# A transformer block on one core: the pooled product as one stacked 96-row matmul, the update scaled in PSUM, and every engine's work list in a new order

## The chip, the cores and the metric

The kernel runs on one core of a Trainium2 chip. The metric is device time in microseconds: 753.0 us is the median of three runs of the kernel before (752.73 to 753.54). The engines are called as the profile calls them: PE (TensorE matmul), PEld (its weight load), DVE (VectorE), ACT (ScalarE), POOL (GpSimd) and SP (SyncE, which here issues the DMAs).

## The reference, cut to what matters

For each of 16 batch entries with 256 positions and 256 features, an adaptive layer norm, an attention and a feed-forward part follow each other:

```python
mod = (silu(c) @ wmod).reshape(16, 6, 1, 256)            # sa, ca, ga, sb, cb, gb
h = layernorm(x) * (1 + ca) + sa
q_sem, k_sem, q_geo, k_geo, v = projections of h          # 16 query heads, 4 key heads; rope on the geo halves
pool(a) = 2 means over 64 positions each (first 128), then the last 128 positions as they are
scores = (q_sem @ k_sem2 + q_geo @ k_geo2) / sqrt(32) * exp(logit_scale), masked by k_pos <= pos
x = x + ga * ((softmax(scores) @ v2) @ Wo)
h = layernorm(x) * (1 + cb) + sb
probs = softmax(h @ w_router); top 4 of 128 experts       # 8 mixing weights per token come of them
basis = silu(h @ w_gate) * (h @ w_up)                     # 8 x 128
x = x + gb * (mix(basis) @ w_down + shared expert)
```

Each query row sees 130 keys: 2 pooled ones and 128 plain ones. The first 128 positions of an entry see almost nothing of this, so the kernel computes their update from three rows per entry ahead of the loop; the attention proper is done for the last 128 positions only.

## The kernel before, in words

A body stands for one batch entry b. It holds the attention of entry b, the projections of entry b+1, and feed-forward work of the tiles m0 = 2b-3, m1 = 2b-2 and m2 = 2b-1 (a tile is 128 positions; an entry has two). All products are made of three fp32r matmuls (`mm3`: high by high, high by low, low by high), but the product of the pooled probabilities, `ppT` (32 rows: 2 pooled keys by 16 heads), with the pooled values, `vwb` (32 by 256), which is one fp32 matmul (L725). `opening` is body 0, then come body 1, a loop over bodies 2 to 14, and bodies 15, 16 and 17, in which ever more parts fall away.

Nothing plans the work: each engine has its own program, written out by hand as a list of steps (`body` of PE, DVE, ACT and POOL), and steps of different engines meet in semaphores. An engine that waits holds everything behind it in its list. The steps that matter below:

- `scores(b, g)`: a mask matmul (L687) and three more into one of three PSUM banks. From g = 3 on it waits for `exps(b, g-3)` of ACT, and that for `maxima(b, g-3)` of DVE.
- `project(b+1)`, `keys_T`, `queries_T`: projections and their transposes; POOL's `keys_and_queries` adds the rotated halves ahead of the transposes.
- `normalise(b, t)` on POOL: scales the probabilities (L456) and the pooled ones (L454).
- `f_norm(n)` (DVE, with `ln2` on POOL), `f_features(n)` (PE transposes, L739), `f_logits`, `f_top4`, `f_coefficients`, `f_coefT(n)` (PE, L777), `f_weights(n)` (PE, L781, then DVE), `f_chunk(n, u, k)` with k = 0 to 4 (PE: six matmuls of 512 columns; then a tanh on ACT and three products on DVE), `f_inner_T`, `f_down`, `f_add(n)` (DVE, L1647 and L1649).
- `f_coefT(n)` waits for `x_done`, that is for `f_add(n-2)`, as both use one PSUM bank.
- `pooled_T(b)` (L718), `project_out(b)` (L725 and 24 matmuls), `add_attention(b)` (DVE, L1562 and L1564), after which `maxima(b+1, 0)` stands.

## Time and profile before

| What | us |
|---|---|
| Median of three runs | 753.0 |
| The profiled execution: its own time | 752.56 |
| The profiled execution: span from first to last instruction | 750.7 |
| PE busy | 690.9 (92%) |
| DVE busy | 584.1 (78%) |
| ACT busy | 376.5 (50%) |
| POOL busy | 247.3 (33%) |

1.86 us of the profiled execution's time lie outside its span. Matmuls overlap in the pipeline, so what counts on PE is the distance from one start to the next and the idle time in brackets, not the busy time. Body 0 begins at 97.6 us, body 1 at 143.2, body 2 at 177.8, body 15 at 666.1 and body 16 at 703.2; all of these are starts of first scores matmuls but the last, which is the end of the attention.

### The profile page before, as it was taken

How to read it: one execution, taken by the hardware profiler on the slowest of the kernel's cores; microseconds unless marked ns; L12 is line 12 of the kernel's file. 1: busy time of each engine (PE TensorE's matmuls, PEld its weight loads, DVE VectorE, ACT ScalarE, POOL GpSimd, SP SyncE). 2: the span in 40 equal slices, each digit the busy share in tenths (PEclk: the TensorE clock that was granted, in tenths of full speed). 3: DMA queues.
4: the chain of work that ended last, by engine and by line, in shares of the span. 5: the costliest groups of instructions: out<-in, count | busy, mean ns of one | idle time of the engine just before them, and what ended most of it. 6: DMA issues, size and time to landing. Idle time of an engine off the chain costs nothing.

```text
span 750.7 us, 14161 instructions
## 1 busy us (share of the span) xinstructions
PE 690.9 (92%) x3990; PEld 563.3 (75%) x3990; DVE 584.1 (78%) x1824; ACT 376.5 (50%) x1249; POOL 247.3 (33%) x327
## 2 busy tenths in 40 slices
PE   3999649789999999999999999999999999998976
PEld 0448536778888888888888888888888888886755
DVE  5659584478888888888888888888888888886764
ACT  1653235355555555555555555555555555554321
POOL 1547403032323242424242424242424242422212
PEclk9655858999999999999999999999999999999998
DMA  7514100200010101000101010100000001010001
GB/s 234 178 49 121 59 0 15 56 2 17 8 31 7 30 7 30 7 30 7 30 7 30 7 30 7 30 7 30 7 30 7 30 7 30 7 31 7 15 9 27
DMA packets 23317, 23.86 MB, mean 32 GB/s; under 512 B 2736, under 2 KB 20928, under 8 KB 23232
## 3 DMA queue, kind: packets, MB, share of 16 engines
q1 hardware_dynamic: 23296, 23.60, 10.9%
q8 instruction: 10, 0.16, 0.1%
q14 instruction: 11, 0.09, 0.0%
HBM read 18.79 MB, written 4.80 MB: 31 GB/s over the span
## 4 chain that ended last, share of the span: by engine, by line
PE 73%; DVE 14%; issue 6%; ACT 4%; DMA 1%; DVEq 1%; POOL 1%; SPq 0%; POOLq 0%
PE ps L520 19%; PE ps L522 18%; PE ps L521 18%; PE ps L703 3%; PE ps L553 2%; PE ps L554 2%; DVE x L1649 2%; PE ps L676 2%; PE ps L687 2%; DVE both L1620 2%; DMA both<-in_L_wmod_dram 1%; PE ps L725 1%; ACT probs L1075 1%; DVE nmax L1536 1%; DVE updf L1647 1%
## 5 line engine op out<-in xcount | busy, mean ns | idle before, releaser
L520 PE MATMUL ps<-wgu_h,fh 128*128 128x512 f32 x320 | 133.8, 418 | 0.0
L521 PE MATMUL ps<-wgu_l,fh 128*128 128x512 f32 x320 | 127.7, 399 | 0.0
L522 PE MATMUL ps<-wgu_h,fl 128*128 128x512 f32 x320 | 127.6, 399 | 0.0
L1075 ACT ACTIVATE probs<-ps,nmax 128x130 f32<-128x130 f32 x256 | 91.3, 375 | 38.1 <-DVE nmax L1536 38.0
L1633 DVE SCALAR_TENSOR_TENSOR prod<-both,w,ps 128x128 f32<-128x128 f32 x256 | 77.6, 345 | 9.9
L474 POOL TENSOR_TENSOR both<-both,prod 128x256 f32<-128x256 f32 x64 | 47.9, 748 | 109.5 <-DVE prod L1633 107.2
L1112 ACT ACTIVATE both<-ps 128x256 f32<-128x256 f32 x160 | 61.7, 386 | 43.7 <-PE ps L522 43.3
L522 PEld LDWEIGHTS ps<-wgu_h,fl 128*128 128x128 f32 x320 | 61.1, 191 | 15.2
L1620 DVE SCALAR_TENSOR_TENSOR both<-both,ps 128x256 f32<-128x256 f32 x160 | 65.9, 412 | 6.3 <-ACT both L1112 6.2
L520 PEld LDWEIGHTS ps<-wgu_h,fh 128*128 128x128 f32 x320 | 61.3, 192 | 8.7 <-DVE prod L1633 0.4
L521 PEld LDWEIGHTS ps<-wgu_l,fh 128*128 128x128 f32 x320 | 61.6, 193 | 7.8
L456 POOL TENSOR_TENSOR probs<-probs,rinv 128x1024 f32<-128x1024 f32 x32 | 60.9, 1903 | 0.0
L454 POOL TENSOR_TENSOR pp<-probs,rinv 128x16 f32<-128x16 f32 x32 | 7.2, 224 | 162.9 <-DVE rinv L1542 162.9
L1081 ACT CAST pT_h<-ps 128x512 fp32r<-128x512 f32 x64 | 38.0, 594 | 33.5 <-PE ps L703 33.1
L1075 ACT ACTIVATION_READ_ACCUMULATOR probs<-ps,nmax 128x1 f32 x256 | 54.3, 212 | 0.0
L1536 DVE TENSOR_REDUCE nmax<-ps 128x2 f32<-128x260 f32 x128 | 48.9, 414 | 4.0 <-PE ps L522 3.9
L471 POOL TENSOR_TENSOR both<-prod 128x256 f32<-128x256 f32 x32 | 25.7, 804 | 78.7 <-DVE prod L1633 78.7
L687 PE MATMUL ps<-mask,id 128*128 128x260 bf16 x128 | 36.8, 287 | 14.6 <-ACT probs L1075 11.6
L1546 DVE TENSOR_TENSOR pT_l<-ps,pT_h 128x512 fp32r<-128x512 f32 x64 | 44.1, 689 | 5.7 <-ACT pT_h L1081 4.9
L520 PE MATMUL ps<-kT_h,qT_h 128*128 128x260 f32 x128 | 48.3, 377 | 0.0
L520 PE MATMUL ps<-wqkv_h,hh 128*128 128x256 f32 (+1 forms) x128 | 46.6, 364 | 0.2 <-DVE hl L1499 0.2
L521 PE MATMUL ps<-wqkv_l,hh 128*128 128x256 f32 (+1 forms) x128 | 44.0, 344 | 0.0
(291 smaller groups left out, 1955.1 us busy)
## 6 DMA issues: line engine op xcount, KB each, us to landing
x<-in_L_attn_x_dram SPq DMA_DIRECT2D x4, 1024.0 KB, 7.6
out_dram<-x SPq DMA_DIRECT2D x32, 128.0 KB, 1.7
gate_a<-gates SPq DMA_DIRECT2D x16, 128.0 KB, 3.0
gate_f<-gates SPq DMA_DIRECT2D x16, 128.0 KB, 3.3
both<-in_L_wmod_dram SPq DMA_DIRECT2D x3, 512.0 KB, 6.7
both<-in_L_attn_Wo_dram SPq DMA_DIRECT2D x4, 256.0 KB, 3.8
both<-in_L_ffn_w_gate_dram SPq DMA_DIRECT2D x2, 512.0 KB, 3.7
both<-in_L_ffn_w_up_dram SPq DMA_DIRECT2D x2, 512.0 KB, 3.7
```

Of the source, the lines that this page charges most:

```text
L456: gp.tensor_tensor(probs[:, 8 * t:8 * t + 8, 0:P], probs[:, 8 * t:8 * t + 8, 0:P], scale.to_broadcast([P, 8, P]), ALU.mult).then_inc(S["p_ ...
L474: gp.tensor_tensor(acc, acc, prod[:, k - 1, :], ALU.add).then_inc(S["mix_sum"], 1)
L520: pe.matmul(out_, lh, rh, start=start, stop=False, **kw)
L521: pe.matmul(out_, lh, rl, start=False, stop=False, **kw)
L522: return pe.matmul(out_, ll, rh, start=False, stop=stop, **kw)
L687: pe.matmul(o, id16[:], mask16[:], start=True, stop=False)
L1075: ins = act.activation(probs[:, h, :], ps[:, A0 + g % 3, NK * s:NK * s + NK], ACT.Exp, bias=nmax[:, h:h + 1], accum_out=psums[:, h:h + 1])
L1112: act.activation(th[(k + u) % 2], ps[:, FR + (k + u) % 2, 0:256], ACT.Tanh, scale=0.5).then_inc(S["th_ready"], 1)
L1536: ve.tensor_reduce(nmax[:, 2 * g:2 * g + 2], ps[:, A0 + g % 3, 0:2 * NK].rearrange("p (s k) -> p s k", k=NK), X, ALU.max, negate=True).the ...
L1546: ve.tensor_tensor(pT_l[:, s, :], ps[:, A3, :], pT_h[:, s, :].bitcast(F32), ALU.subtract).then_inc(S["pT_lo"], 1)
L1620: ve.scalar_tensor_tensor(act_g[r], th[r], 1.0, bank[:, 0:256], ALU.add, ALU.mult).then_inc(S["ag_ready"], 1)
L1633: ins = ve.scalar_tensor_tensor(prod[:, k - 1, P * i:P * i + P], act_g[r][:, P * i:P * i + P], w8[u][:, 2 * (k - 1) + i:2 * (k - 1) + i + ...
```

## The change

Five things are changed.

1. The pooled product. POOL writes the scaled pooled probabilities three times side by side (two multiplications of 128x24 in place of one of 128x16). The transpose then has 96 rows. ACT rounds all of them to fp32r; DVE subtracts that from the last 32 rows, so that these hold the low part. The pooled values come by a DMA that repeats them three times into 96 rows; ACT rounds them, and POOL subtracts in the first 32 rows. One fp32r matmul with 96 rows then makes low by high, high by high and high by low at once.
2. The update of the attention is multiplied by its gate in PSUM, where it stands, and added to x from there.
3. `load_values(0)` also waits for the chain of the first rows, whose buffer it now uses; two semaphores are merged into others.
4. `opening` and a new `closing` are lists of their own for every engine; body 2 stands ahead of the loop, which runs from 3 to 14. `closing` takes the place of bodies 15, 16 and 17, and steps of all three are mixed in it.
5. The steps of `body` stand in another order on every engine. On DVE the loop now wraps later: `f_coefficients`, `add_first`, `f_add`, two chunks and `add_attention` of an entry stand at the head of the next body.

```diff
             def load_values(b):
-                sp.dma_start(vwb[:], vw_dram[b].rearrange("k h n -> (k h) n")).then_inc(S["vw_ld"], 16)
+                sp.dma_start(vw_in, vw_dram[b].rearrange("(a k) h n -> a (k h) n", a=1).to_broadcast([3, NP * H, D])
+                             ).then_inc(S["vw_ld"], 16)
...
-                gp.tensor_tensor(pp[:, :, 8 * t:8 * t + 8].rearrange("p k h -> p h k"),
-                                 probs[:, 8 * t:8 * t + 8, P:NK], scale.to_broadcast([P, 8, NP]), ALU.mult)
+                for k in range(NP):
+                    gp.tensor_tensor(pp[:].rearrange("p (c k h) -> p c k h", c=3, k=NP)[:, :, k, 8 * t:8 * t + 8],
+                                     probs[:, 8 * t:8 * t + 8, P + k].unsqueeze(1).to_broadcast([P, 3, 8]),
+                                     rinv[:, 8 * t:8 * t + 8].unsqueeze(1).to_broadcast([P, 3, 8]), ALU.mult)
...
+            def pooled_values(b):
+                r = slice(0, NP * H)
+                gp.wait_ge(S["vw_hi"], b + 1)
+                gp.tensor_tensor(vw_r[r], vw_in[r], vw_r[r].bitcast(F32), ALU.subtract).then_inc(S["vw_lo"], 1)
...
             def project_out(b):
                 pe.wait_ge(S["oT_lo_r"], 2 * b + 2)
-                pe.wait_ge(S["ppT_ready"], b + 1)
-                pe.wait_ge(S["vw_ld"], 16 * b + 16)
-                pe.matmul(ps[:, AO, 0:D], ppT[:], vwb[:], start=True, stop=False)
+                pe.wait_ge(S["ppT_lo"], b + 1)
+                pe.wait_ge(S["vw_lo"], b + 1)
+                pe.matmul(ps[:, AO, 0:D], ppT[:], vw_r[:], start=True, stop=False)
...
             def pooled(b):
                 act.wait_ge(S["pp_ps"], b + 1)
-                act.copy(ppT[:], ps[0:NP * H, AO, 256:384]).then_inc(S["ppT_ready"], 1)
+                act.copy(ppT[:], ps[0:3 * NP * H, AO, 256:384]).then_inc(S["ppT_hi"], 1)
+
+            def pooled_values(b):
+                act.wait_ge(S["vw_ld"], 16 * b + 16)
+                act.copy(vw_r[:], vw_in).then_inc(S["vw_hi"], 1)
...
+            def pooled(b):
+                r = slice(2 * NP * H, 3 * NP * H)
+                ve.wait_ge(S["ppT_hi"], b + 1)
+                ve.tensor_tensor(ppT[r], ps[r, AO, 256:384], ppT[r].bitcast(F32), ALU.subtract
+                                 ).then_inc(S["ppT_lo"], 1)
...
             def add_attention(b):
...
-                ve.tensor_tensor(upd[:, 0, :], ps[:, AO, 0:D], gate_a[:], ALU.mult).then_inc(S["upd_ready"], 1)
+                ve.tensor_tensor(ps[:, AO, 0:D], ps[:, AO, 0:D], gate_a[:], ALU.mult).then_inc(S["upd_ready"], 1)
                 ve.wait_ge(S["upd_ready"], b + 1)
-                ve.tensor_tensor(x[:, 2 * b + 1, :], x[:, 2 * b + 1, :], upd[:, 0, :], ALU.add
+                ve.tensor_tensor(x[:, 2 * b + 1, :], x[:, 2 * b + 1, :], ps[:, AO, 0:D], ALU.add
                                  ).then_inc(S["x_mid"], 1)
...
-            with ve.Fori(2, B - 1) as b:
+            body(2, True, True)
+            with ve.Fori(3, B - 1) as b:
                 body(b, True, True)
-            body(B - 1, True, False)
-            body(B, False, False)
-            body(B + 1, False, False)
+            closing()
```

How the lists move is shown at three places of DVE's program. The first is in the loop, around the addition of a first tile, `f_add(m1-2)` (it writes `updf`); `rinv` is the inverse of the sums that POOL's second `normalise` waits for. Before:

```order
L1542 RECIPROCAL rinv<-psums 128x8
L1617 REGISTER_ALU
L1620 SCALAR_TENSOR_TENSOR both<-both,ps 128x256
L1633 SCALAR_TENSOR_TENSOR prod<-both,w_1,ps 128x128 x2
L1545 REGISTER_ALU
L1546 TENSOR_TENSOR pT_l<-ps,pT_h 128x512
L1617 ISA
L1620 SCALAR_TENSOR_TENSOR both<-both,ps 128x256
L1624 SCALAR_TENSOR_TENSOR shared<-both,ps 128x256
L1646 ISA
L1647 TENSOR_TENSOR updf<-ps,gate_f 128x256
L1649 ISA
```

The same place now:

```order
L1784 SCALAR_TENSOR_TENSOR coef,s<-rest,ex 128x128
L1788 SCALAR_TENSOR_TENSOR den<-zsum,s 128x1
L1791 RECIPROCAL den<-den 128x1
L1831 ISA
L1832 TENSOR_TENSOR updf<-ps,gate_f 128x256
L1834 ISA
L1834 TENSOR_TENSOR x<-x,updf 128x256
L1720 RECIPROCAL rinv<-psums 128x8
L1723 REGISTER_ALU
L1724 TENSOR_TENSOR pT_l<-ps,pT_h 128x512
L1445 TENSOR_TENSOR early<-ps,tab 128x4x32
```

The addition has moved ahead of two chunks and a split of the probabilities, and ahead of the second `rinv`.

The second place is in the loop at the layer norm of a second tile, `f_norm(m2)` (BN_STATS and what follows); `kT_l` is written by `split_k`. Before:

```order
L1612 TENSOR_SCALAR w_0<-ps,den 128x8
L1550 REGISTER_ALU
L1551 TENSOR_TENSOR oT_l<-ps,oT_h 128x512
L1545 REGISTER_ALU
L1546 TENSOR_TENSOR pT_l<-ps,pT_h 128x512
L1573 ISA
L1573 BN_STATS bst<-x 128x6
L1260 COPY beat<-beat 128x1
L1575 BN_AGGR mv<-bst 128x2
L1578 TENSOR_SCALAR both<-x,mv,rs 128x256
L1521 TENSOR_TENSOR kT_l<-ps,kT_h 64x2x128 x2
```

Now:

```order
L1729 TENSOR_TENSOR oT_l<-ps,oT_h 128x512
L1723 REGISTER_ALU
L1724 TENSOR_TENSOR pT_l<-ps,pT_h 128x512
L1699 TENSOR_TENSOR kT_l<-ps,kT_h 64x2x128 x2
L1702 REGISTER_ALU
L1702 TENSOR_SCALAR kT_h<-kpz_h 128x4x2
L1703 REGISTER_ALU
L1703 TENSOR_SCALAR kT_l<-kpz_l 128x4x2
L1797 TENSOR_SCALAR w_0<-ps,den 128x8
L1758 ISA
L1758 BN_STATS bst<-x 128x6
L1438 COPY beat<-beat 128x1
```

`split_k` and the weights of m1 now stand ahead of the layer norm.

The third place is after the last attention, around the addition of tile 28. Before:

```order
L1592 TENSOR_SCALAR nm<-top 128x1
L1593 MATCH_REPLACE rest<-take,lg 128x128
L1599 SCALAR_TENSOR_TENSOR coef,s<-rest,ex 128x128
L1603 SCALAR_TENSOR_TENSOR den<-zsum,s 128x1
L1606 RECIPROCAL den<-den 128x1
L1620 SCALAR_TENSOR_TENSOR both<-both,ps 128x256
L1633 SCALAR_TENSOR_TENSOR prod<-both,w_1,ps 128x128 x2
L1620 SCALAR_TENSOR_TENSOR both<-both,ps 128x256
L1624 SCALAR_TENSOR_TENSOR shared<-both,ps 128x256
L1647 TENSOR_TENSOR updf<-ps,gate_f 128x256
L1649 TENSOR_TENSOR x<-x,updf 128x256
```

Now:

```order
L1778 MATCH_REPLACE rest<-take,lg 128x128
L1805 SCALAR_TENSOR_TENSOR both<-both,ps 128x256
L1818 SCALAR_TENSOR_TENSOR prod<-both,w_1,ps 128x128 x2
L1784 SCALAR_TENSOR_TENSOR coef,s<-rest,ex 128x128
L1788 SCALAR_TENSOR_TENSOR den<-zsum,s 128x1
L1791 RECIPROCAL den<-den 128x1
L1832 TENSOR_TENSOR updf<-ps,gate_f 128x256
L1834 TENSOR_TENSOR x<-x,updf 128x256
L1805 SCALAR_TENSOR_TENSOR both<-both,ps 128x256
L1818 SCALAR_TENSOR_TENSOR prod<-both,w_1,ps 128x128 x2
L1805 SCALAR_TENSOR_TENSOR both<-both,ps 128x256
L1809 SCALAR_TENSOR_TENSOR shared<-both,ps 128x256
```

The addition now stands ahead of two chunks that it followed. PE's list changes with it: `f_coefT(30)` stands behind `f_down(28)` and a whole chunk, where it stood right behind `f_down(28)`.

## Rows read from the trace of the kernel before

**Rows 1.** The page, busy time of the engines: us, share, instructions.

```profile
PE 690.9 (92%) x3990; PEld 563.3 (75%) x3990; DVE 584.1 (78%) x1824; ACT 376.5 (50%) x1249; POOL 247.3 (33%) x327
```

**Rows 2.** Stretches: length, busy PE, PEld, DVE, ACT, POOL, PE clock, DMA share, GB/s.

```profile
97.50:143.10 45.60, 35.19 (x207) 28.28 (x207) 24.79 (x60) 18.30 (x66) 5.89 (x6) 0.73 0.10 20
...
215.10:666.10 451.00, 446.08 (x2751) 376.98 (x2750) 385.25 (x1224) 251.64 (x876) 153.88 (x217) 1.00 0.06 18
666.10:703.10 37.00, 33.36 (x194) 27.61 (x192) 26.37 (x86) 17.14 (x63) 11.34 (x17) 0.95 0.09 20
703.10:750.80 47.70, 35.64 (x166) 27.58 (x164) 27.61 (x90) 11.33 (x32) 10.68 (x18) 0.89 0.07 16
```

**Rows 3.** PE in order of time at `project_out`: start, us, what, [idle before].

```profile
361.87 0.69 PE L725 MATMUL ps<-vwb,ppT 32*128 32x256 f32 x2
362.49 0.39 PE L520 MATMUL ps<-wo_h,oT_h 128*128 128x256 f32 x1
...
365.45 0.27 PE L777 MATMUL ps<-tab,coef 128*128 128x128 f32 x1
```

**Rows 4.** Waits of PE in bodies 2 to 14: total us, times, longest.

```profile
PE ps L777 <- DVE x L1649: 4.1, 13, 0.3
```

**Rows 5.** PE in order of time: projection to second tile's features; fourth scores.

```profile
347.16 0.39 PE L522 MATMUL ps<-wqkv_h,hl 128*128 128x512 f32 x1
347.86 0.30 PE L777 MATMUL ps<-tab,coef 128*128 128x128 f32 x1 [0.31 <-DVE x L1649]
...
354.34 0.38 PE L739 MATMUL ps<-tab,both 128*128 128x128 f32 x2
...
368.04 0.39 PE L521 MATMUL ps<-wgu_l,fh 128*128 128x512 f32 x1
368.28 0.40 PE L522 MATMUL ps<-wgu_h,fl 128*128 128x512 f32 x1
368.77 0.28 PE L687 MATMUL ps<-mask,id 128*128 128x260 bf16 x1
```

**Rows 6.** DVE in order of time, in the body that begins at 403.1 us.

```profile
421.85 0.99 DVE L1649 TENSOR_TENSOR x<-x,updf 128x256 f32 x1 [0.17 <-DVE updf L1647]
...
423.34 0.69 DVE L1267 TENSOR_TENSOR early<-ps,tab 128x512 f32<-128x512 f32 x1
...
428.20 0.41 DVE L1578 TENSOR_SCALAR both<-x,mv,rs 128x256 f32 x1 [0.93 <-POOL rs L463]
428.53 0.85 DVE L1521 TENSOR_TENSOR kT_l<-ps,kT_h 64x256 fp32r<-64x256 f32 x2
...
440.86 0.42 DVE L1562 TENSOR_TENSOR upd<-ps,gate_a 128x256 f32<-128x256 f32 x1 [0.45 <-PE ps L522]
441.42 0.69 DVE L1564 TENSOR_TENSOR x<-x,upd 128x256 f32 x1
```

**Rows 7.** POOL in order of time, in the same body.

```profile
418.98 0.22 POOL L454 TENSOR_TENSOR pp<-probs,rinv 128x16 f32<-128x16 f32 x1 [5.62 <-DVE rinv L1542]
...
421.82 1.60 POOL L474 TENSOR_TENSOR both<-both,prod 128x256 f32<-128x256 f32 x2
```

**Rows 8.** ACT in order of time, in the same body.

```profile
410.22 0.41 ACT L1041 CAST hh<-hf 128x256 fp32r<-128x256 f32 x1
```

**Rows 9.** Waits of PE from 666 us to the end: total us, times, longest.

```profile
PE ps L777 <- DVE x L1649: 6.7, 3, 3.1
PE ps L750 <- POOL both L477: 2.0, 1, 2.0
PE ps L520 <- DVE mT_l L1640: 1.2, 1, 1.2
...
PE ps L750 <- ACT both L1096: 1.0, 1, 1.0
```

**Rows 10.** A stretch of 3.41 us with a lower granted clock; columns as in rows 2.

```profile
719.68:723.09 3.41, 3.41 (x9) 2.64 (x9) 1.70 (x7) 0.38 (x1) 0.74 (x2) 0.50 0.00 0
```

**Rows 11.** Waits of PE in body 0: total us, times, longest.

```profile
PE ps L687 <- ACT probs L1075: 8.1, 2, 6.7
```

More of the change, by code:

```diff
@@ L295, in real, with looped @@
             return not isinstance(n, int) or 0 <= n < NT
+        def looped(b):
+            return not isinstance(b, int) or 0 < b < B
         @block.sync
@@ L824, in opening @@
                 z_vw(14)
+                probs_T(0, 1, 0)
+                keys_T(1)
                 z_vw(15)
[L826 to L827 removed]
                 z_rows()
[L829 to L832 removed]
+                probs_T(0, 1, 1)
+                queries_T(1)
+                values(0, 1)
+                project_v(1)
+                pooled_T(0)
+                project_out(0)
@@ L850, in body @@
                     to_features(b + 1)
+                if back:
+                    scores(b, 4)
                 if real(m1):
@@ L878, in body @@
                     project(b + 1)
+                if back:
+                    values(b, 0)
                 if real(m1):
@@ L949, in _ @@
             pe.wait_ge(S["mix_done"], 1)
-            opening(0)
+            opening()
             pe.wait_ge(S["piece_lo"], len(SPLIT))
             body(1, True, True)
-            with pe.Fori(2, B - 1) as b:
+            body(2, True, True)
+            with pe.Fori(3, B - 1) as b:
                 body(b, True, True)
-            body(B - 1, True, False)
-            body(B, False, False)
-            body(B + 1, False, False)
+            closing()
         @block.scalar
@@ L1241, in _ @@
             split_v(0)
-            opening(0)
+            opening()
             act.wait_ge(S["z_vw_st"], 64)
             body(1, True, True)
-            with act.Fori(2, B - 1) as b:
+            body(2, True, True)
+            with act.Fori(3, B - 1) as b:
                 body(b, True, True)
-            body(B - 1, True, False)
-            body(B, False, False)
-            body(B + 1, False, False)
+            closing()
         @block.vector
@@ L1745, in body @@
                     split_probs(b, 1, 0)
+                if front:
+                    split_k(b + 1)
+                if real(m1):
+                    f_weights(m1, 0)
                 if real(m2):
                     f_norm(m2, b - 1, 1)
-                if front:
-                    split_k(b + 1)
                 if back:
```

534 lines of the change are left out of this document (384 added, 150 removed).

## The prediction

> **What bounds the kernel now.** I read the page's busy times first: PE is busy 92% of the span, DVE 78%, ACT 50% [rows 1]. An average over unlike stages hides much, so the table of stretches comes next [rows 2]. Bodies 3 to 14 take 451.0 us, 37.58 us each, at the full clock (1.00, the 2.4 GHz level), with PE busy nearly throughout; PE is idle noticeably in body 0 (35.2 us busy of 45.6, clock 0.73) and after the last attention (35.6 of 47.7, clock 0.89). DVE is busy 385 of the 451 us, 85%: it is nearly as full as PE. ACT (252) and POOL (154) have room.
>
> The waits of PE come third. In bodies 2 to 14 one wait is named: `f_coefT` for `f_add`, 0.3 us, 13 times [rows 4]. In order of time it is larger: from the start of the last projection matmul to `f_coefT` there are 0.70 us, where the next start would follow after 0.24 us (368.04 to 368.28), so 0.46 us are lost [rows 5]. A second loss is not named: the fourth scores begin 0.49 us after the matmul before them, 0.25 us late [rows 5]; they wait for the chain from the update through the first maximum to the first exponentials. So 37.58 - 0.46 - 0.25 = 36.9 us of a body are PE's own work.
>
> **The change part by part.** The sum is made against the profiled execution, 752.56 us, which is 0.4 us under the median of the three runs.
>
> *The stacked product.* The fp32 matmul holds PE from 361.87 to 362.49, 0.62 us; the 24 fp32r matmuls of 256 columns behind it take 365.45 - 362.49 = 2.96 us, 0.123 us each [rows 3]. The new matmul is one of these with fewer rows: 0.62 - 0.12 = 0.50 us gone, on the engine that bounds, 16 times: **-8.0 us**. The 96-row transpose has the same 128 moving columns, so I add nothing for it. What comes in must be ready before PE wants it. ACT's rounding of the values is a 256-column cast, 0.41 us [rows 8], and goes with ACT's idle time; POOL's subtraction is like one of its 256-column operations, 1.60 us for two, so 0.8 us [rows 7], in POOL's idle time. POOL's two small multiplications cost about twice 0.22 us [rows 7] in place of once, and so the probabilities come 0.25 us later, twice in a body; PE reaches each set of transposes over a microsecond after that. DVE's new subtraction of 128 columns is between 0 and the 0.42 us of the 256-column one (0.85 for two [rows 6]); I take 0.3. It stands between the transpose and the product; the nine matmuls of `f_down` (9 x 0.123 = 1.1 us) cover ACT's copy and it. If DVE comes late there, PE waits for it with nothing behind, and the 24 matmuls, `f_coefT` and the next scores wait with it.
>
> *The update in PSUM.* The multiplication costs 0.42 us as before. The addition takes 0.69 us where it stands [rows 6]; with a PSUM operand I price it as the multiplication, 0.42 (bounds 0.42 and 0.69). Gain 0.3 us a body on DVE, which pays for the new subtraction there. The addition of a tile with both operands in SBUF took 0.99 us while POOL ran its two sums, 421.82 to 423.42 [rows 6, 7], against the 0.42 of a like-sized operation.
> The Trainium skill (SBUF — State Buffer, section SBUF: two separate sides) says that a DVE operation with two SBUF inputs and a GpSimd operation that reads SBUF exclude one another for a whole instruction. The 0.99 us agree with that. By it an addition from PSUM is free of POOL, and on the other side POOL's new subtraction can hold up DVE; that is the fourth rival.
>
> *The new order of the loop.* First, `f_add(m1-2)` moves ahead of two chunks and away from POOL's sums, and `f_coefT(m1)` moves behind `values(b, 0)` (six matmuls of 512 columns, 6 x 0.24 = 1.4 us). Both give more than the 0.46 us that are lost there, so this wait goes: -0.46. Second, `split_k` (0.85 us [rows 6] and two small copies of 8 columns, an estimated 1.1 in all) now stands ahead of `f_norm(m2)`. DVE begins its large rotation at 423.34 and normalises the tile from 428.20 to 428.61, 5.3 us; with `split_k` between it is 6.4 us [rows 6]. The rotation began 1.0 us after the start of the last projection matmul (423.34 less two bodies of 37.58 is 348.18, against 347.16) [rows 5, 6]. So the features can be transposed 7.4 us after that matmul. PE gets there after 354.34 - 347.16 - 0.46 = 6.7 us [rows 5]: it waits 0.7. A part of the 5.3 us was DVE waiting for things that PE held up by its own 0.46, so the wait is between 0.2 and 0.7; I take 0.55. Third, the chain ahead of the fourth scores: the addition is 0.27 us shorter, but DVE's list between the last `f_top4` and the update is longer by `normed` and the new subtraction (an estimated 0.5, its one large operation being of the 0.42 us kind, and the 0.3 above), and DVE waited only 0.45 us there [rows 6]. These cancel to about 0.1 us worse: the loss stays near 0.25, and I add 0.05 (bounds -0.25 and +0.6). The order of the loop thus comes to -0.46 + 0.55 + 0.05 = +0.14 us a body, and with the product a body takes 37.58 - 0.50 + 0.14 = 37.2 us. For 13 bodies: **+1.8 us** (bounds: all waits gone, -0.71 a body, -9; the worst of each, +0.84, +11).
>
> *Opening.* The largest waits of body 0, 8.1 us, are for the first exponentials [rows 11]. The first maximum now stands behind one more product of the first-row chain, which delays it by about 1.3 us (less what `normed` took ahead of it); in return the first rows' transposes and products fill PE's next wait of 1.4 us (the smaller part of the 8.1, the longest being 6.7), and the tile's norm is away from the front. I take **-1 us** (bounds -3.5 and +2, from these waits).
>
> *Closing.* From 666 us on PE waits 6.7 us in three `f_coefT`, 2.0 and 1.2 in the last tile's chain, and 1.0 for the features of the next tile [rows 9]. In each of the three cases where `f_coefT` waited, a stretch of 3.41 us at granted clock 0.50 (the 1.2 GHz level) follows within 4 us [rows 10], of which the row shows one (PE is busy throughout the others too); half of it is lost, 1.7 us, 5.1 us in all. In the new lists `f_add(n-2)` stands ahead of the chunks, and PE has a chunk, 6 x 0.24 = 1.4 us, between `f_down(n-2)` and `f_coefT(n)`; two DVE operations of 0.42 us take less. So the 6.7 us go. The wait of 1.0 us for features stays and comes twice, as `f_inner_T` stands right behind `f_features` in both cases: +1.0. The last tile's 3.2 us stay. Of the three slow stretches I let one stay behind these waits: -3.4. Sum: -6.7 + 1.0 - 3.4 = **-9.1 us** (bounds -11.8, all of the waits in `f_coefT` and slow stretches gone, and -4, the waits only moved).
>
> Sum: -8.0 + 1.8 - 1.0 - 9.1 = -16.3 us. 752.56 - 16.3 = 736.3; with the 0.4 us to the median, **736.5 us**. From the likeliest case's own bounds I give it 731 to 742.
>
> **The rivals.**
> *All of the loop's waits go.* The lists may overlap more than my pricing by single chains shows. For it: PE has 36.9 us of own work, DVE 32.1 us busy a body [rows 2], so there is room. Then 13 x (0.14 + 0.71) = 11 us less: 725.5 us. Against it: `f_norm(m2)`, which is late by the rows.
> *The closing keeps its waits.* The 6.7 us are a chain through PE, DVE, POOL and ACT for one tile; shuffling may move them to the transposes. Then -4 in place of -9.1: 741.5 us.
> *DVE's lateness takes over, and the kernel is slower.* If the transposed keys of the next entry wait for POOL, whose pooled products and two sums (1.60 us) stand ahead of the rotated keys, then `split_k`, `f_norm(m2)` and all of DVE behind them are late, and the update with them; PE then waits at `keys_T`, the features and the fourth scores, one after another. From 1.4 us more a body than I forecast, the kernel is slower than before; at 1.6 us, 13 x 1.6 = 21: 757 us. Against it: POOL is busy 154 of 451 us.
> *POOL holds DVE.* The 0.8 us of POOL's subtraction fall on DVE operations of the router, every body, and DVE has no room for it: 13 x 0.6 to 0.8 = 8 to 10 us: 745.5 us. The exclusion is the one that the Trainium skill states on the page named above.
> *The stacked product costs what the fp32 one cost.* Then the 8.0 us stay: 744.5 us. Against it are the 24 neighbours of the same type.
>
> **How the numbers follow.** Chances: the forecast 0.53, all waits gone 0.13, the closing keeps its waits 0.14, slower through DVE 0.07, POOL holds DVE 0.10, the product as dear 0.03. The range for 8 in 10 reaches down into the first rival and up to the fourth: 728 to 745 us. Below lie most of the 0.13 (0.09), above the 0.07 and a few hundredths. A measurement of this kernel can tell 0.2%, 1.5 us, from no change. Faster by more than that: everything but the slow case and its neighbourhood, 0.91; within it 0.02; slower 0.07.
>
> **What would show it.** Product: PE's start of the first `wo` matmul about 0.12 us after the stacked one's. Order: the `f_coefT` wait of the loop is gone from the waits, a wait of PE for DVE's normalised tile stands at L783's transposes, and bodies are 37.2 us apart. Opening: body 1 begins 1 to 2 us earlier. Closing: from the first scores of body 15 to the end about 75 us in place of 84.6, with at most one or two slow stretches. I am wrong if the bodies are at 36.4 us or above 37.6, or if the end is not shorter by at least 6 us.

## The result, and the profile after

The changed kernel takes 747.55 us (median; 745.79 to 747.88 in 4 runs) against 753.27 us of the kernel before in the same session (752.73 to 753.72): ratio 0.9928, interval 0.9902 to 0.9955. It is 5.7 us faster; 16.5 us had been forecast. The profiled execution has a span of 746.1 us against 750.7.

The page's busy times, as in [rows 1]:

```profile
PE 682.5 (91%) x3974; PEld 560.8 (75%) x3974; DVE 590.1 (79%) x1840; ACT 383.8 (51%) x1265; POOL 262.7 (35%) x375
```

Three stretches, with the columns of [rows 2]: body 0, bodies 3 to 14 (from their first scores), and from the first scores of body 15 to the end.

```profile
97.73:142.91 45.18, 33.91 (x206) 26.71 (x207) 25.47 (x61) 18.30 (x67) 7.03 (x9) 0.77 0.10 22
216.79:672.79 456.00, 444.15 (x2737) 378.94 (x2737) 388.07 (x1237) 257.05 (x888) 165.08 (x253) 1.00 0.08 20
672.79:746.10 73.31, 62.99 (x356) 50.62 (x353) 55.38 (x180) 29.18 (x96) 23.95 (x38) 1.00 0.07 23
```

The end did better than forecast: 73.3 us, where before it was 37.0 + 47.7 = 84.7 [rows 2], and at a clock of 1.00 in place of 0.95 and 0.89. Body 0 is 0.4 us shorter. The loop went the wrong way: 456.0 / 12 = 38.00 us a body against 37.58 [rows 2], where 37.2 had been forecast. PE is busy 2 us less in the twelve bodies and idle 7 us more.

PE around the product, in order of time (start, us, what, [idle before]), one body of the loop that begins at 407.08 and ends at 445.07; it answers to [rows 3]:

```profile
441.63 0.36 PE L769 MATMUL ps<-vw_r,ppT 96*128 96x256 f32 x1 [0.19 <-issue]
441.82 0.29 PE L565 MATMUL ps<-wo_h,oT_h 128*128 128x256 f32 x1
...
444.68 0.27 PE L821 MATMUL ps<-tab,coef 128*128 128x128 f32 x1
445.07 0.28 PE L732 MATMUL ps<-mask,id 128*128 128x260 bf16 x1
```

The stacked matmul holds PE for 0.19 us, where the fp32 one held it for 0.62 [rows 3]: that step did what it should (in kernels where it comes without a wait it holds PE for 0.12 us, as forecast: 442.60 to 442.72 in e1 below). But PE waits ahead of it, and after `f_coefT` (L821) the next body's scores come 0.39 us later, where in the kernel before they came 0.11 us later (365.45 to 365.56). The waits of PE in bodies 2 to 14 answer to [rows 4]:

```profile
PE ps L783 <- DVE both L1763: 5.2, 13, 0.5
PE ps L732 <- ACT probs L1187: 2.9, 11, 0.4
PE ps L769 <- issue: 2.5, 13, 0.2
PE ps L732 <- issue: 0.9, 4, 0.3
```

The one wait of before, `f_coefT` in mid-body, is gone. In its place stand the features of the second tile (L783, forecast), the fourth scores (L732) and the product (L769). DVE at the end of the same body answers to [rows 6]:

```profile
439.53 0.89 DVE L1775 COPY take<-top 128x4 f32<-128x4 f32 x1
...
441.24 0.29 DVE L1737 TENSOR_TENSOR ppT<-ps,ppT 32x128 fp32r<-32x128 f32 x1
...
443.93 0.42 DVE L1834 TENSOR_TENSOR x<-x,updf 128x256 f32 x1 [0.15 <-DVE updf L1832]
...
446.33 0.42 DVE L1747 TENSOR_TENSOR ps<-ps,gate_a 128x256 f32<-128x256 f32 x1
446.92 0.42 DVE L1749 TENSOR_TENSOR x<-x,ps 128x256 f32 x1 [0.16 <-DVE ps L1747]
```

The update begins 446.33 - 445.07 = 1.26 us after the next first scores; before, it began at 440.86, 0.16 us after them, and DVE had stood 0.45 us ahead of it [rows 6]. A copy of four columns takes 0.89 us (0.17 in the middle of the same body). POOL, and then ACT, at that time:

```profile
438.97 0.72 POOL L472 TENSOR_TENSOR vw_r<-upd,vw_r 32x256 fp32r<-32x256 f32 x1 [5.58 <-ACT vw_r L1206]
439.67 0.73 POOL L486 TENSOR_TENSOR both<-prod 128x256 f32<-128x256 f32 x1
```

```profile
438.49 0.41 ACT L1206 CAST vw_r<-upd 96x256 fp32r<-96x256 f32 x1
440.40 0.26 ACT L1202 CAST ppT<-ps 96x128 fp32r<-96x128 f32 x1 [1.50 <-PE ps L763]
440.65 0.40 ACT L1220 ACTIVATE ex<-lg,nm 128x128 f32<-128x128 f32 x1
```

POOL's new subtraction waits 5.58 us for ACT's cast, with the first mix sum standing behind it in POOL's list; the two then run one after the other, and DVE's copy ends with the second (440.42 against 440.40). PE's waits from 672.8 us to the end, which answer to [rows 9]:

```profile
PE ps L794 <- ACT both L1212: 2.0, 2, 1.0
PE ps L794 <- POOL both L492: 1.9, 1, 1.9
...
PE ps L565 <- DVE mT_l L1825: 1.2, 1, 1.2
PE ps L821 <- DVE x L1834: 0.3, 1, 0.3
```

Of the 6.7 us in `f_coefT` 0.3 are left, and the second wait of 1.0 for features came, as forecast.

### The profile page after: what moved, and what is told of

The parts are those of the page before. It is cut to its first block, busy times and chain, and to the rows that moved or that the text cites. A ratio compares the mean times of both kernels' runs of the same rounds, so it can differ in the third digit from the quotient of the medians.

```text
span 746.1 us, 14114 instructions
## 1 busy us (share of the span) xinstructions
PE 682.5 (91%) x3974; PEld 560.8 (75%) x3974; DVE 590.1 (79%) x1840; ACT 383.8 (51%) x1265; POOL 262.7 (35%) x375
## 3 DMA queue, kind: packets, MB, share of 16 engines
q1 hardware_dynamic: 24112, 24.65, 11.7%
## 4 chain that ended last, share of the span: by engine, by line
PE 54%; DVE 26%; issue 7%; ACT 6%; DMA 2%; POOL 2%; DVEq 1%; SPq 0%; POOLq 0%
PE ps L565 14%; PE ps L567 14%; PE ps L566 14%; DVE prod L1818 3%; PE ps L748 3%; DVE both L1805 3%; PE ps L598 2%; DVE qT_l L1708 2%; PE ps L599 2%; PE ps L732 2%; ACT probs L1187 2%; DVE take L1775 1%; DMA both<-in_L_wmod_dram 1%; DVE pT_l L1724 1%; ACT kT_h L1174 1%
## 5 line engine op out<-in xcount | busy, mean ns | idle before, releaser
L1228 ACT ACTIVATE both<-ps 128x256 f32<-128x256 f32 x160 | 58.4, 382 | 53.3 <-PE ps L567 53.2
L462 POOL TENSOR_TENSOR pp<-probs,rinv 128x24 f32<-128x24 f32 x64 | 14.2, 243 | 170.4 <-DVE rinv L1720 170.4
L732 PE MATMUL ps<-mask,id 128*128 128x260 bf16 x128 | 36.7, 287 | 18.4 <-ACT probs L1187 14.7
L1714 DVE TENSOR_REDUCE nmax<-ps 128x2 f32<-128x260 f32 x128 | 50.6, 416 | 2.5 <-PE ps L567 2.3
L567 PE MATMUL ps<-wqkv_h,hl 128*128 128x256 f32 (+1 forms) x128 | 43.8, 342 | 0.0
```

Source lines behind the costliest of these rows:

```text
L567: return pe.matmul(out_, ll, rh, start=False, stop=stop, **kw)
L732: pe.matmul(o, id16[:], mask16[:], start=True, stop=False)
L1228: act.activation(th[(k + u) % 2], ps[:, FR + (k + u) % 2, 0:256], ACT.Tanh, scale=0.5).then_inc(S["th_ready"], 1)
L1714: ve.tensor_reduce(nmax[:, 2 * g:2 * g + 2], ps[:, A0 + g % 3, 0:2 * NK].rearrange("p (s k) -> p s k", k=NK), X, ALU.max, negate=True).the ...
```

## The experiments

Whole times carry an interval of 0.1 to 0.6%. One reason is body 0: it took 45.2 to 49.0 us in kernels whose `opening` is the same, and PE's granted clock in it differs from execution to execution (0.77 at 45.2 us in the changed kernel, 0.68 at 48.6 us in e17). Bodies 4 to 13 repeat within 0.3 us in one execution (in most kernels within 0.1), and kernels with all but the same loop agree from one execution to another (before 37.58 and e5 37.59, changed kernel 38.00 and e4 38.01), so verdicts on the loop go by them. "Body" is the mean of bodies 3 to 14 (first scores of body 15 less those of body 3, by 12; before 37.58), "end" is from the first scores of body 15.

| kernel | body | end | median | ratio to before, interval |
|---|---|---|---|---|
| changed kernel | 38.00 | 73.3 | 747.55 | 0.9928 (0.9902 to 0.9955) |
| e1 early values | 37.85 | 74.0 | 745.98 | 0.991 (0.9881 to 0.994) |
| e2 norm first | 38.26 | 73.3 | 752.24 | 1.0 (0.9979 to 1.0021) |
| e4 take by max | 38.01 | 73.4 | 748.21 | 0.9948 (0.9909 to 0.9987) |
| e6 product only | 38.53 | 87.0 | 767.13 | 1.0207 (1.0165 to 1.0249) |
| e7 add ahead | 37.82 | 74.2 | 746.88 | 0.9908 (0.9892 to 0.9924) |
| e8 early and add | 37.50 | 74.3 | 741.18 | 0.9844 (0.9832 to 0.9857) |
| e9 and norm | 37.47 | 74.2 | 741.88 | 0.9854 (0.9831 to 0.9877) |
| e5 closing only | 37.59 | 74.4 | 743.60 | 0.9873 (0.9858 to 0.9888) |
| e12 order only | 37.56 | 74.9 | 740.97 | 0.9874 (0.9814 to 0.9934) |
| e10 maxima ahead | 38.03 | 74.0 | 749.52 | 0.9965 (0.993 to 1.0) |
| e11 norm filled | 37.58 | 74.2 | 743.14 | 0.9893 (0.9835 to 0.9951) |
| e13 no low part | 37.54 | 74.2 | 745.28 | 0.9889 (0.9833 to 0.9945) |
| e14 order, norm filled | 37.00 | 74.4 | 734.53 | 0.9774 (0.9727 to 0.9822) |
| e15 product, norm filled | 37.02 | 74.3 | 735.18 | 0.9777 (0.9727 to 0.9828) |
| e16 route first | 36.92 | 74.1 | 734.26 | 0.9769 (0.9719 to 0.9818) |
| e17 row ahead | 36.73 | 73.4 | 731.65 | 0.9734 (0.9689 to 0.978) |

e13 and e16 leave a part of the product out, so they are tests and no kernels to use. The theories carry the numbers that the expectations give them; none has number 4.

### First theories: POOL's hold, or the second tile's norm

**e1**, the pooled values early, on ACT and on POOL:

```diff
 ACT      exps(b, 4)
+         pooled_values(b)
          f_inner(m1 - 2)
...
-         pooled_values(b)
          pooled(b)
 POOL     normalise(b, 0)
+         pooled_values(b)
          normalise(b, 1)
...
-         pooled_values(b)
```

> The changed kernel (747.55 us), with only the two steps on the pooled values moved inside each body of the loop: ScalarE's cast from the eighth-but-last place of its list to just behind the fifth pair of exps, GpSimd's subtraction from the end of its list to between the two normalisations. Theory 1 (GpSimd's late subtraction, with the first mix sum queued right behind it, holds VectorE's 128x4 copy of the top four for 0.72 us, and TensorE pays for that at the stacked product 0.26, at the fourth scores 0.24 and ahead of the next scores 0.28): the copy takes 0.17 us again, 0.6 to 0.78 us go from each of 14 bodies, 736.5 to 739.5 us. Theory 2 (the loop's loss is only that the second tile's normalisation stands behind split_k, 0.54 us per body): nothing changes, 746.5 to 748.5. Theory 3 (VectorE's list is longer by its own operations and is late with or without the hold): 0 to -3 us, 744.5 to 747.5.

The copy took 0.17 us and the wait at the product went, but a body is only 0.15 us shorter. Theory 1 fell as a price, though its hold is real; 745.98 us is in the range of theory 3. The rows of DVE, and then of PE, at the end of a body say what held it:

```profile
440.85 0.17 DVE L1774 COPY take<-top 128x4 f32<-128x4 f32 x1
...
442.02 0.29 DVE L1736 TENSOR_TENSOR ppT<-ps,ppT 32x128 fp32r<-32x128 f32 x1 [0.22 <-ACT ppT L1201]
...
445.13 0.42 DVE L1833 TENSOR_TENSOR x<-x,updf 128x256 f32 x1 [0.15 <-DVE updf L1831]
```

```profile
445.70 0.30 PE L820 MATMUL ps<-tab,coef 128*128 128x128 f32 x1
446.27 0.28 PE L731 MATMUL ps<-mask,id 128*128 128x260 bf16 x1 [0.27 <-issue]
```

Freed from POOL, DVE now stands for ACT's cast (0.22 us). And the next scores begin 0.72 us after the end of DVE's second addition (446.27 - 445.55), exactly as in the changed kernel (445.07 - 444.35).

**e2**, the second tile's normalisation ahead of `split_k`:

```diff
+         f_norm(m2, b - 1, 1)
          split_k(b + 1)
          f_weights(m1, 0)
-         f_norm(m2, b - 1, 1)
```

> The changed kernel, with only VectorE's normalisation of the second feed-forward tile moved ahead of split_k and of the weights' scaling in each body, as the kernel before had it. Theory 2: TensorE's wait for that tile's features (0.38 us, 0.54 us of pitch) goes in 14 bodies, -5.5 to -7.6 us, 740 to 742. Theory 1 with VectorE as the limit behind it: TensorE comes earlier to the stacked product and waits there for the same late subtraction, so 0 to -2 us, 745.5 to 747.5.

A miss for both: 0.26 us longer. The wait at L783 grew to 0.69 us and is now for the scaling of the weights. That scaling stood behind `split_k` already; this edit put the normalisation ahead of both, so that the scaling comes later still, and it is no clean test of theory 2:

```profile
435.01 0.41 PE L783 MATMUL ps<-tab,both 128*128 128x128 f32 x2 [0.69 <-DVE w L1797]
```

**e4**, the copy in another form:

```diff
-ve.tensor_copy(take[:, 0:4], top8[:, 0:4])
+ve.tensor_tensor(take[:, 0:4], top8[:, 0:4], top8[:, 0:4], ALU.max)
```

> The changed kernel, with every order kept, and VectorE's 128x4 copy of the top four written as a tensor_tensor maximum of the values with themselves (the same result). Theory 1 in its narrow form (GpSimd holds a copy from SBUF to SBUF, while two-input operations beside GpSimd kept their time, as 128x256 f32 at 0.41 to 0.45 us during the 1.90 us normalisation): the operation takes 0.15 to 0.2 us beside GpSimd's two, 0.72 us of VectorE go, 0.6 to 0.78 us per body, 736.5 to 739.5 us, as in the run with the early values. Theory 1 in its wide form (GpSimd holds any small SBUF operation): 0.9 us as before, 747 to 748. Theory 2: the operation may be short, and the time stays at 746.5 to 748.5.

The wide form of the hold is right, and the time stays:

```profile
439.66 0.88 DVE L1775 TENSOR_TENSOR take<-top 128x4 f32<-128x4 f32 x1
```

**e6**, the product and the update in PSUM in the kernel before (its orders and its closing; of the edit only the product's steps are shown):

```diff
+pe.matmul(ps[:, AO, 0:D], ppT[:], vw_r[:], start=True, stop=False)   # 96 rows
...
 ACT      f_tanh(m1, 0, 3)
+         pooled_values(b)
          pooled(b)
 DVE      split_v(b + 1)
+         pooled(b)
          add_first(b)
 POOL     ln2(m2)
+         pooled_values(b)
```

> The kernel before (753.3 us) with the stacked product and the update scaled in PSUM alone: its own orders, its own last bodies; the new steps stand at the same places as in the changed kernel (ScalarE's cast just ahead of that of the transposed weights, GpSimd's subtraction last, VectorE's subtraction behind split_v). The product saves 0.42 us in each of 16 bodies (-6.7). Theory 1: the copy of the top four is held there too, 0.72 us, of which VectorE's 0.45 us of idle time at the end of the body covers a part; with the new 0.29 us subtraction VectorE is late by 0.3 to 0.6 us more in 14 bodies (+4 to +8), 750 to 755 us. Theory 2 (only the order costs): -5 to -8 us, 745 to 748.

Far worse than either theory: 38.53 us a body, +0.95, in an order that was not touched. This turned the question round: the product costs without any new order. PE, then DVE:

```profile
442.40 0.35 PE L738 MATMUL ps<-vw_r,ppT 96*128 96x256 f32 x1 [0.77 <-POOL vw_r L468]
```

```profile
441.66 0.29 DVE L1578 TENSOR_TENSOR ppT<-ps,ppT 32x128 fp32r<-32x128 f32 x1 [0.69 <-ACT ppT L1103]
441.98 1.25 DVE L1583 TENSOR_TENSOR x<-x,upd 128x256 f32 x1
```

ACT, POOL and DVE hand the operands on late, one after another, and DVE's addition beside POOL's two operations takes 1.25 us in place of 0.41. The larger of PE's two waits stands at the next fourth scores: 14.0 us in the twelve bodies, against 9.1 at the product.

### Theory 5: TensorE's last step waits for DVE's addition

`f_coefT(m2)`, last in PE's body, waits for `x_done` of the second tile's `f_add`, since both use one PSUM bank. **e7**:

```diff
-         normed(b + 1)
          f_coefficients(m2 - 2)
+         f_add(m0 - 2, b - 3, 1)
+         normed(b + 1)
          add_first(b - 1)
-         f_add(m0 - 2, b - 3, 1)
```

> The changed kernel with one move: at the head of VectorE's body, the addition of the second feed-forward tile's update (L1832, L1834) stands ahead of the next sequence's normalisation and of the first tile's row addition, not behind them. Theory 5, formed after the first four runs: TensorE's transposition of the second tile's coefficients, last in its body, waits until VectorE has finished that addition, and the next scores come 0.72 us after it (after: the addition ends at 37.27 us of the body, the next scores start at 37.99; early values 37.16 and 37.88; norm first 37.49 and 38.21). The addition comes 0.93 us earlier, TensorE is then held by its own work and the late product: 37.7 us per body, 0.27 us less in 13 or 14 bodies, -3.8 us against the changed kernel, ratio to the kernel before 0.987 to 0.989. If the length of VectorE's list up to the next maxima set the body (theory 1 in any form, theory 3), nothing changes: 38.0 us per body, ratio 0.992 to 0.995.

38.00 to 37.82, near the 37.7 expected. The scores now follow `f_coefT` after 0.11 us again (445.04, 445.15), so this link is shown; part of it came back at the fourth scores (0.36):

```profile
445.04 0.27 PE L821 MATMUL ps<-tab,coef 128*128 128x128 f32 x1
445.15 0.27 PE L732 MATMUL ps<-mask,id 128*128 128x260 bf16 x1
...
448.72 0.28 PE L732 MATMUL ps<-mask,id 128*128 128x260 bf16 x1 [0.36 <-ACT probs L1187]
```

**e8** has the edits of e1 and e7 together.

> The early pooled values and the addition ahead, together. Theory 5: each alone gives little (0.11 measured, 0.27 expected), since the other stands beside it; together the product no longer waits (0.19) and the end of the body is TensorE's own, 37.4 us per body, -0.6 us in 14 bodies, -8 us against the changed kernel, ratio to the kernel before 0.981 to 0.984. If the two add up plainly: 37.6 us. If the addition was not what held TensorE: 37.9 us, ratio 0.991.

0.50 us together, where the parts gave 0.15 (0.11 in the text above is from single bodies) and 0.18: each had covered part of the other's gain. Two waits of PE are left in twelve bodies:

```profile
PE ps L731 <- ACT probs L1186: 5.8, 12, 0.5
PE ps L782 <- DVE both L1762: 4.9, 12, 0.4
```

**e9** is e8 with another order in the middle of DVE's body:

```diff
-         split_k(b + 1)
          f_weights(m1, 0)
          f_norm(m2, b - 1, 1)
+         split_k(b + 1)
```

> As the last, and VectorE's order in the middle of the body is weights' scaling, normalisation of the second tile, then split_k. In the run with the normalisation first the wait for the second tile's features did not go: it became a wait of 0.70 us for the weights' scaling, which that run had moved behind split_k. With the scaling first theory 2 as now stated (that wait costs 0.4 to 0.54 us per body once nothing later holds the body) gives 36.9 to 37.1 us per body, -5 us more, ratio 0.974 to 0.978. If the wait reappears elsewhere: 37.4 us as the last.

A miss: 37.47. The features' wait went, and one of 0.3 us for the last split probabilities came (3.5 us in twelve bodies): turning round DVE's list there only moves the wait.

**e5**, the new closing in the kernel before:

```diff
-body(B - 1, True, False)
-body(B, False, False)
-body(B + 1, False, False)
+closing()
```

> The kernel before (its product, its update, its orders in the loop), with the changed kernel's written-out last bodies alone, without the steps that its loop has already done by then and without the new steps on the pooled values. If the closing's gain is its own: last scores to the end 84.6 to about 73.5 us, 742 us, ratio 0.985 (0.983 to 0.987), and no stretch at the half clock between 160 us and the end. If the gain came from the product or the scaled update there: at most half of it, 747 us, ratio 0.992.

As expected: 84.6 to 74.4 us. The closing's gain is its own.

### The fourth corner, and what moves VectorE

**e12**, the new orders with the old product:

```diff
-vw_r = sb("vw_r", [3 * NP * H, D], F32R)
+vwb = sb("vwb", [NP * H, D])
...
-pooled_values(b)    # ACT and POOL
-pooled(b)           # DVE
```

> The changed kernel's orders (loop, first and last bodies) and its scaled update, with the product of the pooled values as the kernel before has it: 32 rows in f32, no cast of 96 rows, no subtraction on GpSimd nor on VectorE. With 37.57 us (before's order, old product), 38.53 (before's order, new product) and 37.99 (both new) it is the fourth corner. Theory 5 (the new steps around the product, by way of VectorE's late addition and the late product, make the loop longer, not the order alone): VectorE's addition is done some 1.0 us earlier (0.32 + 0.72), TensorE is its own limit, 37.99 - 0.19 - 0.28 + 0.42 = 37.9 us, less what the fourth scores come earlier, 37.65 to 37.95 us, ratio to the kernel before 0.990 to 0.994. The prediction's own sum (order alone +0.14): 37.7. If the order itself costs the whole 0.93 us by which the loop missed its forecast: 38.4 us, ratio 1.0.

| body, us | old product | stacked product |
|---|---|---|
| orders of before | 37.58 | 38.53 |
| new orders | 37.56 | 38.00 |

The order costs nothing, and the stacked product costs 0.44 us a body in the new order, 0.95 in the old. One corner is not clean: only 37.58 is without the update in PSUM, so the 0.95 and the order's -0.02 have that update in them (0.27 us of DVE's time); the 0.44 has not. PE's only wait in e12 is the forecast one:

```profile
PE ps L769 <- DVE both L1735: 5.8, 12, 0.5
```

**e10** is e8 with another head of DVE's body:

```diff
-         normed(b + 1)
          add_first(b - 1)
          f_chunk(m1 - 2, 0, 3)
+         maxima(b, 0)
          f_chunk(m1 - 2, 0, 4)
          add_attention(b - 1)
-         maxima(b, 0)
          f_weights(m2 - 2, 1)
          maxima(b, 1)
          maxima(b, 2)
+         normed(b + 1)
```

> The early values and the addition ahead (37.50 us per body), and at the head of VectorE's body the first maxima of the scores stand ahead of the fifth chunk and of the attention update, and the next sequence's normalisation behind the third maxima. The wait left at the fourth scores is 0.50 us (for the first pair of exps, which wait for those maxima, 2.4 us into the body). If VectorE's lateness there is all of it: 37.0 to 37.1 us per body, -6 us against that run, ratio to the kernel before 0.975 to 0.978. If it only goes to the next wait (the second tile's features, 0.41 now): 37.3 to 37.5 us, ratio 0.981 to 0.985.

A miss to the bad side: 38.03. The fourth scores wait no more, but `normed` now stands ahead of the first tile's norm, and PE waits twice a body for features (10.5 us in 24 waits).

**e11** is e10 with the second tile's norm filled:

```diff
 ve.bn_aggr(mv[:], bst[:]).then_inc(S["f_var"], 1)
+if between is not None:
+    between()          # split_k(b + 1)
 ve.wait_ge(S["f_rs"], n + 1)
```

> As the last, and split_k is done between the two halves of the second tile's normalisation, in the 0.93 us in which VectorE waits for GpSimd's inverse deviation; the weights' scaling stands ahead of both. The run with the normalisation ahead of split_k got nothing (37.47 against 37.50): its wait for the features went, and a wait of 0.31 us for the last pair of split probabilities came. Here VectorE's list gets shorter by the idle 0.93 us instead of being turned round: both waits go, 36.5 to 36.8 us per body, ratio 0.966 to 0.972. If VectorE's list isn't what TensorE waits for: as the last run.

0.45 us less than e10: the second tile's waits are gone. The first tile's remain (5.8 us in twelve waits), so the 36.5 to 36.8 was missed.

### Theory 6 falls, theory 7 stands

**e13** is e8 without DVE's subtraction:

```diff
-pe.wait_ge(S["ppT_lo"], b + 1)
+pe.wait_ge(S["ppT_hi"], b + 1)
...
-pooled(b)      # DVE
```

> The run with early values and addition ahead (37.50 us per body), without VectorE's subtraction that makes the low part of the transposed weights: left out is that part of the product alone (the third 32 rows hold the rounded values), TensorE's, ScalarE's and GpSimd's work is the same. Theory 6, from the four corners (37.57, 38.53, 37.99, and 37.56 for the new order with the old product): the stacked product does save TensorE 0.42 us, and VectorE's 0.29 us subtraction, with the 0.2 us in which VectorE stands for ScalarE's cast ahead of it and the 0.26 us behind it, makes VectorE late at the next first maxima and takes it back as the 0.50 us wait at the fourth scores. Without it: 37.0 to 37.15 us per body, -5 to -7 us against that run. If the product's saving on TensorE is not real, or ScalarE and GpSimd are what holds it: 37.4 to 37.5 us.

37.54: nothing gained, theory 6 is wrong. DVE, then ACT:

```profile
440.93 0.29 DVE L1783 SCALAR_TENSOR_TENSOR coef<-rest,ex 128x128 f32<-128x128 f32 x1 [0.78 <-ACT ex L1219]
```

```profile
440.06 0.26 ACT L1201 CAST ppT<-ps 96x128 fp32r<-96x128 f32 x1 [1.80 <-PE ps L762]
440.23 0.40 ACT L1219 ACTIVATE ex<-lg,nm 128x128 f32<-128x128 f32 x1
```

What DVE no longer does, it now waits: for exps that stand on ACT behind a cast that waits for PE. The same cast stands ahead of the same exps in e12, at no cost. PE from the transpose of the pooled probabilities to the next fourth scores, in e12 and then in e13:

```profile
471.66 0.27 PE L748 MATMUL ps<-tab,pp 128*32 128x128 f32 x1
...
479.66 0.28 PE L717 MATMUL ps<-mask,id 128*128 128x260 bf16 x1
```

```profile
439.75 0.27 PE L762 MATMUL ps<-tab,pp 128*96 128x128 f32 x1
...
447.73 0.28 PE L731 MATMUL ps<-mask,id 128*128 128x260 bf16 x1 [0.51 <-ACT probs L1186]
```

Both take 8.0 us. In e12 PE is busy all that time; in e13 the cheaper product lies in the same stretch, and PE waits at its end for a chain through ACT and DVE that begins at the same transpose. **e16** is e13 with those two exchanged:

```diff
+         f_route(m2)
          pooled(b)
-         f_route(m2)
```

> The run without the low part (left out, as there: VectorE's subtraction for the third 32 rows of the product), with one pair of steps exchanged on ScalarE: the exps of the second tile's router stand ahead of the cast of the transposed pooled weights, not behind it. Theory 6 fell with that run: 37.51 us with and without the subtraction, since VectorE then stood 0.78 us for those exps. Theory 7: ScalarE's in-order list is the link; the cast waits for TensorE's transposition 33.0 us into the body (1.80 us of idle ScalarE), the exps behind it come 0.5 us later than the maximum that they need, VectorE's coefficients, its addition, its chunks and the next first maxima follow, and TensorE waits 0.51 us at the fourth scores. With the exps first, VectorE is 0.5 us earlier: 37.0 to 37.1 us per body, ratio to the kernel before 0.978 to 0.984. If the exps are not on the path: 37.4 to 37.5 us.

36.92, a little better than expected; DVE waits 0.15 us there and the fourth scores not at all. DVE, then PE over the same stretch, now 7.37 us:

```profile
434.23 0.29 DVE L1783 SCALAR_TENSOR_TENSOR coef<-rest,ex 128x128 f32<-128x128 f32 x1 [0.15 <-ACT ex L1219]
```

```profile
433.69 0.28 PE L762 MATMUL ps<-tab,pp 128*96 128x128 f32 x1
...
441.06 0.28 PE L731 MATMUL ps<-mask,id 128*128 128x260 bf16 x1
```

With e12 this sizes the product's whole saving: 37.56 - 36.92 = 0.64 us a body, and 8.00 - 7.37 = 0.63 in the stretch.

**e14** is e12, and **e15** is e8, with the filled norm of e11 (e14's expectation stands first).

> The new orders with the old product (37.56 us per body, 741.0 us), and split_k between the two halves of the second tile's normalisation, behind the weights' scaling. The only wait left on TensorE there is 0.485 us for that tile's features. If it goes and nothing takes its place: 37.0 to 37.1 us per body, -6.5 us, ratio to the kernel before 0.977 to 0.981, the fastest of all. If it moves to the last split probabilities, as in the run with the normalisation ahead: 37.4 us.

> The early values and the addition ahead with the new product (37.50 us per body), and the same filling of the normalisation. TensorE's wait for the features (0.41) goes, VectorE is 0.93 us earlier behind it, so its first maxima are earlier too, and the 0.50 us at the fourth scores shrinks: 36.6 to 36.9 us per body, ratio 0.971 to 0.976. If VectorE's late end of the body is set by ScalarE's cast of the transposed weights and not by its own list, the fourth scores keep their wait: 37.1 us.

e14 came as expected, with no wait of PE in bodies 3 to 14: the busy time is the whole stretch.

```profile
212.57:656.59 444.02, 444.02 (x2751) 380.40 (x2749) 372.55 (x1224) 250.63 (x876) 153.40 (x218) 1.00 0.06 19
```

e15, with the stacked product, is no better (37.02, near its second case): its 0.5 us at the fourth scores stayed, and DVE stands for ACT's cast and exps there (0.23 and 0.26 us). **e17** is e15 with `add_first` back ahead of DVE's subtraction:

```diff
          split_v(b + 1)
+         add_first(b)
          pooled(b)
...
-         add_first(b - 1)
```

> The run with the stacked product, early values, addition ahead and filled normalisation (37.02 us per body, 735.2 us), with VectorE's row addition for the first tile back in the place where the kernel before had it, ahead of the subtraction for the product: it does 0.4 us of work in the 0.20 us and 0.26 us in which VectorE stands there for ScalarE's cast and exps. Theory 7: VectorE's first maxima come 0.35 to 0.45 us earlier and the 0.44 us wait left at the fourth scores nearly goes: 36.6 to 36.75 us per body, -4 to -6 us against that run, ratio to the kernel before 0.969 to 0.973, the first run that keeps the product's saving. If ScalarE's cast alone sets that end: 37.0 us, ratio 0.977.

The body is as expected, with all of the computation kept, and of the named wait 0.3 us are left in twelve bodies:

```profile
220.53:661.26 440.73, 439.08 (x2738) 378.35 (x2736) 375.36 (x1237) 254.52 (x888) 169.53 (x253) 1.00 0.07 21
```

In order of time a part of the wait is still there, without a name:

```profile
480.50 0.40 PE L566 MATMUL ps<-wgu_h,fl 128*128 128x512 f32 x1
481.03 0.28 PE L731 MATMUL ps<-mask,id 128*128 128x260 bf16 x1
```

The fourth scores begin 0.53 us after the matmul before them, in e14 and e16 0.24: about 0.3 us a body are still lost, and e17 keeps 0.27 us (37.00 - 36.73) of the product's 0.64. No run in the new orders has the exps ahead of the cast with all of the computation kept; by an estimate from e14 and e16 a body could come down to 37.00 - 0.64 = 36.4 us.

At 731.65 us e17 is the fastest. Its median is below e14's, but the intervals overlap; what is certain is the loop, 36.73 against 37.00. Its body 0 took 48.6 us in the profiled execution, against 43.0 in e14. Of this 3.4 us are not its own: the changed kernel, with the same `opening`, took 45.2. Why the rest is longer stays open; in the changed kernel PE waits 1.7 us for the product's subtraction there.

## Why the prediction was wrong

- **The stacked product, -8.0 us: this step failed.** The saving on PE was there: 0.12 us in place of 0.62 where nothing is late (e1), 0.64 us a body in e16. What failed is "What comes in must be ready before PE wants it", priced at nothing: the new operations were laid into idle time of ACT and POOL and set against 0.3 us gained on DVE, and no wait behind them was followed.

  Between e12 and the changed kernel the twelve bodies differ by 456.0 - 450.7 = +5.3 us, bodies 0 to 2 by 119.1 - 115.4 = +3.7, the end by 73.3 - 74.9 = -1.6, the start by -0.6: +6.8 in place of -8.0. The +5.3 is firm; body 0 and the end also differ in granted clock (0.77 against 0.80, and 1.00 against 0.96).

  In the changed kernel DVE carries 0.72 us of hold and 0.29 of subtraction more than in e12, and PE waits for it in three places: at the product, at the fourth scores, and in `f_coefT(m2)`, for DVE's addition of the second tile's update (`f_add`, L1834), which ended 37.27 us into the body, in e12 36.00 and before 35.24 (e7, e8). Behind these, and seen only when they are gone (e8, e13), lies another link: ACT's cast, which waits for PE, stands ahead of the router's exps, and DVE's coefficients and all up to the fourth scores wait for these. This chain runs beside the product, so a faster product alone gains nothing there; with the exps first, and without DVE's subtraction, it gains all (e16).

  The text had said that PE would wait with nothing behind it if DVE came late at the product; it put no price on it. POOL's longer multiplications were rightly priced at nothing: no wait of PE for them is among those named.
- **The order of the loop, +0.14 us a body:** measured -0.02 (e12, with the update in PSUM). Its parts: the `f_coefT` wait in mid-body is gone; the features' wait is 0.48 us of idle time and costs 0.56 of a body (37.56 - 37.00, e12 less e14) against 0.55; the fourth scores don't wait. These give 37.58 - 0.46 - 0.25 + 0.56 = 37.43; the 0.13 to 37.56 stay open (PE's own work is 37.00 in e14, where 36.9 was read). The order alone came out better than forecast, so a body of 37.2 failed by the product; 38.00 is past the prediction's own sign of being wrong, 37.6.
- **Opening, -1 us:** not settled. By order alone body 0 is 42.9 us (granted clock 0.80) against 45.6 (0.73); with the product 45.2 (0.77), and 45.2 to 49.0 in other kernels with that `opening`. PE's longest wait, for the first exps, is 7.9 us where two of them took 8.1 [rows 11].
- **Closing, -9.1 us:** -9.7 in e12 and -10.2 in e5, -11.3 with the product (granted clock 0.96, 0.97 and 1.00 there). All three stretches at half clock went in the changed kernel, where one had been kept.
- **The update in PSUM:** the addition takes 0.42 us, as priced; the 0.3 us saved on DVE did not pay for the rest.
- **The rivals.** "POOL holds DVE" named the hold, 0.72 us in every body, and 745.5 us is near the result. But its price was too high: without the hold a body gains 0.15 (e1), or 0.32 with the addition moved (37.82 - 37.50, e7 to e8), where 0.6 to 0.8 was the price; so the hold is a part of the reason, and the nearness is in part luck. The Trainium skill (SBUF — State Buffer, section SBUF: two separate sides) lets a GpSimd operation lock out a DVE copy in a two-port mode, or, if it reads SBUF, a DVE operation with two SBUF inputs, for a whole instruction. The copy (0.89), the maximum (0.88) and e6's addition (1.25) agree with it. "DVE's lateness takes over" had the engine right and the entry wrong: not the keys, but the operands of the product.

The sum: 734.4 us of span was forecast (750.7 - 16.3) and 746.1 came, 11.7 more: 14.8 by the product, less 3.1 by which order, opening and closing did better (-11.4 in e12, -8.3 forecast). The 736.5 us of the text is itself 0.2 short of its sum, 753.0 - 16.3 = 736.7.

## What to carry to other kernels

A cheaper instruction on the bound engine is worth its saving only if the operands that it newly needs leave the other engines' lists as they were: follow each new helper to every wait that stands behind it in its engine's queue, up to the next thing that the bound engine waits for. If a chain through other engines leaves the bound engine ahead of the instruction and comes back behind it, it can be as long as the bound engine's own work, and a cheaper instruction in between then only makes the wait longer (8.0 us in e12 and in e13). Fill each wait of an in-order engine with work that needs nothing of it, and test two changes in all four combinations before one of them is blamed. Single edits at two covered links gave 0.15 and 0.18 us, both together 0.50.

## What the runs showed of the hardware

- DVE's copy of 128x4, begun 0.56 us into a POOL operation, did not come in between that one and the next, which followed at once: it ended with the second (440.42, 440.40). DVE's addition in e6, begun 0.44 us into such a pair, also outlasted both (its end 443.23, theirs 442.25 and 442.94).
- Where the last matmul of PE's loop was released late, the first of the next turn came 0.39 us (changed kernel) or 0.57 us (e1) after it, not 0.11, and 0.72 us after the end of the DVE operation that released it (changed kernel 0.72, e1 0.72, e2 0.73). The profile gives no releaser for it, or calls it "issue".
